# Attention and a mixture of experts: routing slots computed ahead of shares, and the last tiles one by one

## The diff under test

- The routing of a tile finds slots (rank, place, slot) before the six shares (sum, reciprocal, product); scatters wait for the slots (12 of the tile's 16 counted operations) and no longer for the share (15).
- In the last chunk, VectorE finds the first tile's slots ahead of the second tile's choice of experts. The second tile's slots, and its rank on TensorE, come one side step later than before (`after(2, 0)` in place of `after(1, 2)`). The shares of both come last.
- In the other chunks, scatters of the second tile, counts, ranks, bias additions and residual loads move by a few steps, and the zeroing of `y_hbm` moves by two steps of every four.
- The outputs of the last two experts leave one by one, not as a pair.
- The last two of the 16 final tiles are measured and normalized one by one. In the very last, VectorE adds its three weighted rows to `base` while TensorE adds its own, and then adds the two sums; TensorE's product of `base` with the identity falls away there. A tile's store is issued ahead of the next tile's normalization.

```diff
+        def outputs_at(n):
+            if n >= NI - 2:
+                return range(n, n + 1)
+            return range(n - 1, n + 1) if n >= NS and n % 2 else range(0)
...
+        FINAL = [range(t, t + 2) for t in range(0, NT - 2, 2)] + [range(t, t + 1) for t in (NT - 2, NT - 1)]
...
-                if s >= 35 and (s - 35) % 32 == 0 and (s - 35) // 32 < END:
-                    load_resid((s - 35) // 32, 0)
+                if s >= 30 and (s - 30) % 32 == 0 and (s - 30) // 32 < END:
+                    load_resid((s - 30) // 32, 0)
...
-                elif s % 4 == 2 and E <= s < E + 4 * NZ:
+                elif s % 4 == 0 and E <= s < E + 4 * NZ:
                     e.dma_start(y_pieces[(s - E) // 4], zero_hbm[:, 0:2 * C]).then_inc(d_yzero, 16)
...
             # GpSimd, chunk_end
-                yield from to(P0 + 18)
+                yield from to(P0 + 16)
                 count(c, 0)
                 yield from to(P1)
-                e.wait_ge(v_route[0], K_ROUTE * c + 15)
+                e.wait_ge(v_route[0], K_ROUTE * c + 12)
...
-                    yield from to(P1 + (24 if c < END - 1 else 48) + k)
+                    yield from to(P1 + (20 if c < END - 1 else 48) + k)
...
             # GpSimd, last_end
                 for j in range(2):
                     yield from to(after(1 + j, 2))
-                    e.wait_ge(v_route[j], K_ROUTE * c + 15)
+                    e.wait_ge(v_route[j], K_ROUTE * c + 12)
                     for k in range(TOPK):
                         scatter(c, j, k)
...
-                if s >= 38 and (s - 38) % 32 == 0 and (s - 38) // 32 < END:
-                    bias_resid((s - 38) // 32, 0)
+                if s >= 35 and (s - 35) % 32 == 0 and (s - 35) // 32 < END:
+                    bias_resid((s - 35) // 32, 0)
...
-                if s - END * H * STEPS in (28, 30):
-                    bias_resid(END, (s - END * H * STEPS - 28) // 2)
+                if s - END * H * STEPS in (31, 33):
+                    bias_resid(END, (s - END * H * STEPS - 31) // 2)
...
             # VectorE, last_end
+                for j, choice, slots in ((0, after(0, 1), after(0, 2)), (1, after(0, 2), after(2, 0))):
+                    yield from to(choice)
+                    for part in (score_experts, choose, mark, mark_any, write_codes):
+                        part(c, j)
+                    yield from to(slots)
+                    for part in (pick_rank, find_place, find_slots):
+                        part(c, j)
+                yield from to(after(2, 1))
                 for j in range(2):
-                    yield from to(after(0, 1 + j))
-                    for part in (score_experts, choose, mark, mark_any):
+                    for part in (sum_top, share, keep_weights):
                         part(c, j)
-                yield from to(after(1, 0))
-                for j in range(2):
-                    for part in (sum_top, share, pick_rank, find_place, find_slots, keep_weights):
-                        part(c, j)
-                    yield from to(after(1, 2))
...
             # VectorE, the final tiles
+                for u in part:
+                    if u < NT - 1:
+                        e.wait_ge(p_comb, u + 1)
+                        add_got(u)
+                    else:
+                        e.wait_ge(d_got[u % NG], 16 * (u // NG + 1))
+                        add_got(u)
+                        e.wait_ge(p_comb, u + 1)
+                        e.wait_ge(v_acc, ACC * u + ACC)
+                        e.tensor_tensor(base[:, u, :], comb(u), base[:, u, :], ALU.add).then_inc(v_acc, 1)
...
             # TensorE, last_end
                 rank(c, 0)
-                yield from to(after(1, 2))
+                yield from to(after(2, 0))
                 rank(c, 1)
```

More of the change, by code:

```diff
@@ L254, in build @@
                 takes += [("down", n)]
-            elif n >= NS and n % 2:
-                takes += [("down", n - 1), ("down", n)]
+            takes += [("down", i) for i in outputs_at(n)]
         place_of = {take: i for i, take in enumerate(takes)}
@@ L326, in y_pair @@
         def y_pair(n):
-            return NS + 2 * ((n - NS) // 2) + 2
+            return n + 1 if n == NI - 2 else NS + 2 * ((n - NS) // 2) + 2
         def x_piece(i):
@@ L437, in load_up @@
             elif g == NB - 1:
-                e.wait_ge(v_route[1], K_ROUTE * END + 15)
+                e.wait_ge(v_route[1], K_ROUTE * END + 9)
             else:
@@ L453, in build, with measured @@
         ACC = TOPK - BY_PE
+        FINAL = [range(t, t + 2) for t in range(0, NT - 2, 2)] + [range(t, t + 1) for t in (NT - 2, NT - 1)]
+        part_of = {u: n for n, part in enumerate(FINAL) for u in part}
+        def measured(n):
+            return 2 * n + 2 + 2 * (FINAL[n].stop)
         def sync(e):
@@ L672, in chunk_end @@
                 scatter(c, 0, 5)
-                yield from to(P1 + 18)
+                yield from to(P1 + 16)
                 count(c, 1)
                 for k in range(0, TOPK, 2):
-                    yield from to(P1 + (24 if c < END - 1 else 48) + k)
+                    yield from to(P1 + (20 if c < END - 1 else 48) + k)
                     if k == 0:
-                        e.wait_ge(v_route[1], K_ROUTE * c + 15)
+                        e.wait_ge(v_route[1], K_ROUTE * c + 12)
                     scatter(c, 1, k)
@@ L735, in gpsimd @@
                 side_step(jobs)
-                if n >= NS and n % 2:
-                    if n == NS + 1:
+                for i in outputs_at(n):
+                    if i == NS:
                         e.wait_ge(d_yzero, 16 * NZ)
[L739 to L747, removed]
+                    g, y = i - NS, i % NY
+                    e.wait_ge(v_rowat, 2 * g + 2)
+                    for t in range(2):
+                        y_made(e, g, t)
+                        e.indirect_dma_start(
+                            y_hbm, bass.IndirectOffsetOnAxis(row_at[:, 2 * g + t:2 * g + t + 1], 0),
+                            y_out[y][:, t, :], None, bounds_check=T * TOPK - 1,
+                            oob_is_err=False).then_inc(d_y[y], 16)
                 side_step(jobs)
-            def final_root(t):
-                e.wait_ge(v_fin, 6 * (t // 2) + 6)
-                e.tensor_tensor(f_rstd[:, t:t + 2], f_mv[:, t:t + 2, 1], half_neg[:, :].to_broadcast([P, 2]),
+            for n, part in enumerate(FINAL):
+                tiles = slice(part.start, part.stop)
+                e.wait_ge(v_fin, measured(n))
+                e.tensor_tensor(f_rstd[:, tiles], f_mv[:, tiles, 1], half_neg[:, :].to_broadcast([P, len(part)]),
                                 ALU.pow).then_inc(g_froot, 1)
[L754 to L759, removed]
+                e.wait_ge(g_froot, 2 * n + 1)
+                e.tensor_tensor(f_shift[:, tiles], f_shift[:, tiles], f_rstd[:, tiles], ALU.mult).then_inc(g_froot, 1)
         def scalar(e):
@@ L815, in flip_x1 @@
                 if j and c < END:
-                    e.wait_ge(v_route[0], K_ROUTE * c + 15)
+                    e.wait_ge(v_route[0], K_ROUTE * c + 9)
                 elif c and not j:
-                    e.wait_ge(v_route[1], K_ROUTE * (c - 1) + 15)
+                    e.wait_ge(v_route[1], K_ROUTE * (c - 1) + 9)
                 e.activation(routing_of(c, j).x1_t[:, :, :], bank_of(c, j)[:, :].rearrange("p (k q) -> p k q", k=KC),
@@ L912, in scalar @@
                 side_step(jobs)
[L913 to L920, removed]
+                for i in outputs_at(n):
+                    e.wait_ge(p_down, y_pair(i))
+                    y_free(e, i)
+                    halves = slice(1 - i % 2, 2)
+                    e.activation(y_out[i % NY][:, halves, :],
+                                 slot_of_take("down", i)[:, :].rearrange("p (t n) -> p t n", t=2)[:, halves, :],
+                                 ACT.Copy).then_inc(a_y, 1)
                 side_step(jobs)
@@ L932, in normalize_out @@
             def normalize_out(u):
-                e.wait_ge(g_froot, u - u % 2 + 2)
+                e.wait_ge(g_froot, 2 * part_of[u] + 2)
                 e.activation(base[:, u, :], base[:, u, :], ACT.Identity, bias=f_shift[:, u:u + 1],
@@ L943, in scalar @@
                     make_diag(u)
+                if u >= 4:
+                    store_out(u - 4)
                 if 3 <= u < NT + 3:
                     normalize_out(u - 3)
-                if u >= 4:
-                    store_out(u - 4)
         def diag(u, k):
@@ L1079, in mark_any, with write_codes @@
                                 ALU.max).then_inc(done, 1)
-            def sum_top(c, j):
-                own, done, at = routing_of(c, j), v_route[j], K_ROUTE * c
+            def write_codes(c, j):
                 e.scalar_tensor_tensor(
[L1084 to L1094, removed]
+                    out=sent_of_chunk(c, j)[:, C:WITH].bitcast(U32), in0=routing_of(c, j).top_f[:, :],
```

(68 more changed lines are left out.)

## The program it belongs to

```python
x = layernorm(x + attention(x))                 # 8 heads, softmax(q k / sqrt(8)) v, then Wo
shared = silu(x @ g_s) * (x @ y_s) @ w_shared_down
scores = sigmoid(x @ w_gate)                    # 64 experts
w, e = top_k(scores, 6); w = w / w.sum(-1)      # shares
pos = place of (token, choice) in its expert's list, in order of tokens; dropped at 256 and above
x_disp[e, pos] = x                              # 64 x 256 rows
y = (silu(x_disp @ gate_e) * (x_disp @ up_e)) @ w_down
out = layernorm(x + shared + sum_k w_k * y[e_k, pos_k])
```

## Where the time went without the edit

| what | value |
| --- | --- |
| median of three runs | 1345.26 us |
| the profiled execution: its time, its span | 1344.09 us, 1342.4 us |
| busy TensorE, VectorE, ScalarE, GpSimd | 1267.6, 1060.6, 910.0, 536.1 us |
| TensorE busy from 290 to 420 us (attention) | 127.59 of 130 us |
| TensorE busy from 940 to 1040 us (last chunk's routing, shared tiles), granted clock | 87.31 of 100 us, 0.95 |
| TensorE busy from 1100 to 1200 us (experts), share of the DMA engines | 93.09 of 100 us, 1.00 |
| TensorE busy from 1280 to 1343 us (last tiles), share of the DMA engines | 46.73 of 63 us, 0.84 |

### Profiler output for the unedited kernel

How to read it: one execution, slowest core, us unless ns; L and a number is a source line. 1 busy time by engine, 2 the same in 40 slices (tenths; PEclk the granted TensorE clock), 3 DMA queues, 4 the chain that set the end, 5 groups by cost and what they waited for, 6 DMA issues and landing times. The chain is left out here.

```text
span 1342.4 us, 24392 instructions
## 1 busy us (share of the span) xinstructions
PE 1267.6 (94%) x8128; PEld 1063.2 (79%) x8128; DVE 1060.6 (79%) x2020; ACT 910.0 (68%) x1639; POOL 536.1 (40%) x534
## 2 busy tenths in 40 slices
PE   7999999999999999999999999999879999999596
PEld 6888899898799799899799799799767777777232
DVE  5623788799799799889889889889667998998276
ACT  5421688788688688688688788788424676676242
POOL 0002222334424524524424424435342776777311
PEclk9999999999999999999999999999989999999799
DMA  8888366112424424424424424446647999994697
GB/s 271 283 285 282 116 222 193 46 42 84 137 67 133 141 64 134 143 62 137 142 62 137 140 64 136 134 164 197 227 152 238 351 377 371 362 335 167 245 407 294
DMA packets 103465, 253.16 MB, mean 189 GB/s; under 512 B 17315, under 2 KB 39971, under 8 KB 99888
## 3 DMA queue, kind: packets, MB, share of 16 engines
q1 hardware_dynamic: 83120, 196.79, 44.7%
q0 software_dynamic: 17920, 50.62, 9.8%
q10 hardware_dynamic: 2304, 4.20, 0.8%
HBM read 177.87 MB, written 134.91 MB: 233 GB/s over the span
## 5 line engine op out<-in xcount | busy, mean ns | idle before, releaser
L861 ACT ACTIVATE p_hi<-slot 128x512 fp32r<-128x512 f32 x512 | 279.0, 596 | 110.8 <-PE slot L1432 97.2
L701 POOL TENSOR_TENSOR p_lo<-prob,p_hi 128x512 fp32r<-128x512 f32 x128 | 166.2, 1299 | 432.5 <-ACT prob L863 431.8
L1445 PE MATMUL slot<-k_stack,q_stack 128*128 128x512 f32 x1024 | 300.5, 416 | 0.9 <-DVE p_lo L1183 0.9
L878 ACT ACTIVATE prob<-prob,row_min 128x1024 f32<-128x1024 f32 x256 | 296.6, 1159 | 0.4 <-DVE prob L1208 0.2
L1183 DVE TENSOR_TENSOR p_lo<-slot,p_hi 128x512 fp32r<-128x512 f32 x384 | 251.0, 681 | 43.2 <-ACT p_hi L861 41.1
L1470 PE MATMUL pv_acc<-p_hi,v_pair 128*128 128x256 f32 x1024 | 264.3, 291 | 4.8 <-POOL p_lo L701 3.8
L1432 PE MATMUL slot<-ident,prob 128*128 128x128 f32 x2048 | 265.4, 273 | 1.3 <-ACT prob L878 1.3
L1470 PE MATMUL pv_acc<-p_lo,v_pair 128*128 128x256 f32 x1024 | 253.9, 281 | 0.0
L1432 PEld LDWEIGHTS slot<-ident,prob 128*128 128x128 f32 x2048 | 230.0, 141 | 1.9 <-issue 1.7
L1470 PEld LDWEIGHTS pv_acc<-p_hi,v_pair 128*128 128x128 f32 x1024 | 192.7, 188 | 18.6 <-issue 8.6
L1470 PEld LDWEIGHTS pv_acc<-p_lo,v_pair 128*128 128x128 f32 x1024 | 192.8, 188 | 12.4 <-issue 3.4
(11 more groups left out here) (180 smaller groups left out, 2082.8 us busy)
## 6 DMA issues: line engine op xcount, KB each, us to landing
disp_hbm<-zero_hbm SPq DMA_DIRECT2D x64, 518.0 KB, 6.5
rows<-disp_hbm SPq DMA_DIRECT2D x64, 518.0 KB
y_hbm<-zero_hbm SPq DMA_DIRECT2D x48, 512.0 KB
got<-y_hbm SPq DMA_DIRECT2D x16, 1536.0 KB, 11.9
q_stack<-q_hbm SPq DMA_DIRECT2D x128, 128.0 KB
up_w<-in_L_ffn_w_up SPq DMA_DIRECT2D x64, 256.0 KB
down_w<-in_L_ffn_w_down SPq DMA_DIRECT2D x32, 256.0 KB
q_hbm<-q_hi SPq DMA_DIRECT2D x8, 512.0 KB, 2.7
```

The lines of the kernel that those rows point to most:

```text
L701: e.tensor_tensor(p_lo[1][:, 2:4, :], prob[:, m % 2, :, (4 * u + 2) * P:(4 * u + 4) * P], p_hi[1][:, 2:4, :].bitcast(F32), ALU.subtract).t ...
L861: e.activation(p_hi[b][:, two, :], view[:, two, :], ACT.Copy).then_inc(a_phi, 1)
L878: e.activation(keys, keys, ACT.Exp, bias=row_min[:, me % 2, j, 1:2], scale=-1.0, accum_out=row_sum[:, me % 2, j, half:half + 1]).then_inc( ...
L1445: made = e.matmul(slot[:, n * BANK:(n + 1) * BANK], qs[:, part, j * P:(j + 1) * P], k_stack[:, ms % H, keys], start=part == 0, stop=part == 1)
```

## Expected

The prediction took the change to act at two edges of a stretch that TensorE nearly fills. About 4.5 us, 3 us and 0.6 us (last outputs one by one) were summed to 8 us, giving 1337 us, range 1332 to 1342.

## Measured

New time over old: 1.0234, so slower.

The changed kernel takes 1376.58 us (median of 8 runs, 1370.6 to 1382.34), the kernel before 1344.65 us in 8 runs beside it: a ratio of 1.0234, 95% interval 1.0211 to 1.0257. It is slower by 2.3%, where 0.6% faster was predicted.

A forecast was written before the change was run, and what follows sets the result against it.

The forecast's parts named there:

- In the attention the moved steps lie on engines with slack; I count nothing.: Attention: the moved steps were claimed to sit on engines with slack, so no gain or loss was counted.
- The way to the other side: Last chunk's routing holds TensorE and lowers its clock, moved loads disturb attention heads: about 1350 us; chance of slower 0.05.
- The first edge: From attention to experts: last chunk's scatters start about 5 us sooner, net gain about 4.5 us.
- The price: Last chunk: the second tile's choice ends later, ahead of a subtraction TensorE waits for; estimated cost 1.7 us.
- the slow turns: First edge: eight TensorE turns taking 1.97 us, 1.04 elsewhere; turns and products no longer slow would give 1 to 2 us.
- the wait for reloaded rows: First edge: TensorE's 4.77 us wait for the scattered rows to be reloaded, counted as 4.8 us to gain.
- The end: Last final tiles: weighted products run beside TensorE's 2.84 us, statistics and normalization no longer queue; about 3 us less.
- The sum of the gains: Whole kernel: the gains at the edges, with nothing counted in the attention, were put at 8 us.

## Looking back

### Why the prediction was wrong

**The step that failed: "In the attention the moved steps lie on engines with slack; I count nothing."** The changed kernel is 37.7 us late at the end of the attention. TensorE runs the attention of the kernel before with 1 to 2 us of idle time in 130, so what it waits for VectorE comes on top, whatever slack VectorE has. The change made two such waits for nearly each of the 14 tiles (two in each of seven chunks), 41.0 us together:

- *The bank, 21.3 us in 14 waits.* The rank of a tile's tokens (a TensorE product into the PSUM bank `misc`) was moved two side steps forward, one step of a quarter of a head, and so into the last step of a head. At the end of that step TensorE spreads the head's reciprocals through the same bank. VectorE reads the rank only after its own subtraction and row minimum, so TensorE stands 1.5 us on average. Before, the rank fell into the first step of the next head, with three steps in hand. With VectorE's read alone half a step sooner, this wait falls to 1.0 us and the ratio to the time of the kernel before from 1.0234 to 1.0045.
- *The subtraction, 19.7 us in 13 waits.* The three small slot operations now stand at the head of a step in which GpSimd starts its own subtraction. The first, on 128x6 elements, takes 1.28 us instead of 0.16 us, and the third 0.85 us in the median instead of 0.17 us. VectorE's subtraction comes that much later, and the score product waits for the slot that it frees. With the slots alone half a step later, where the first takes 0.15 us in the median and 0.60 us at most, this wait falls to 2.0 us and the ratio to 1.0122.
- With both half steps the ratio is 0.9943, and with all of the ranking two side steps later 0.9937. So these two waits are the cause of the loss.

The first could have been seen beforehand: the code has the spread wait for the last reader of `misc`, and counting side steps (two to a step, so 14 + 15 and 38 + 15) puts both tiles' ranks into a fourth step. Of the second, the trace of the kernel before has one sign: there the third slot operation once took 1.24 us beside GpSimd, and 0.17 us in the median of 13. Putting the rank into other columns of that bank was not tried. The Trainium skill, "PSUM — Partial Sum Buffer", section "PSUM bank collisions raise a hardware error", says that two engines on one bank and the same partitions collide whatever the columns; no run here shows it.

**The way to the other side** was put as TensorE held by the last chunk's routing at a lower clock, and moved loads disturbing the heads, 1350 us, with a chance of 0.05 for slower. The loss came by another way: TensorE was held in the seven other chunks and at the full clock. It was not the loads: with the moved loads, biases, zero stores and scatters put back the ratio was 1.0311.

**The first edge, scatters of the last chunk that start sooner, about 4.5 us: the size was about right, a part of the way was not.** From the last attention product to the first gather of the final tiles the changed kernel is 4.7 us shorter. In this is the gain of the last experts' outputs leaving one by one, for which 0.6 us had been counted: GpSimd's gap of 0.88 us there is now 0.30 us. Its wait before the last chunk's first scatter fell from 5.31 to 0.82 us. The price came as said: TensorE waits 2.80 us for the subtraction behind the second tile's choice, where it had been 0.98 us, 1.8 us more against the 1.7 us estimated. Two things did not come as said. The second tile's scatters were to follow without a gap, but GpSimd waits 1.28 us for their slots, at 1025.97. And the slow turns, which were to go with the wait for reloaded rows, have moved: the eight turns behind the new wait take 1.94 us, as the eight behind the old one took 1.97 us. The granted clock is 0.93 and 0.73 in the two stretches of 10 us from 1010 to 1030 us; before it was 0.83 from 980 to 990 us and 0.66 from 1000 to 1010 us.

**The end, VectorE's last three products beside TensorE's and the last tiles one by one, about 3 us: over-sized.** From the first gather to the end it is 1.1 us less (82.5 to 81.3 us). From the start of TensorE's last products it is 1.7 us less (12.2 to 10.5 us); those start 0.6 us later after the first gather than before, and why is not shown. TensorE's 2.8 us left the path, but VectorE took its place: it must add and measure the tile before last first, so its three products for the last tile run from 1365.80 to 1368.12, behind the end of TensorE's at 1366.64, and the extra addition of 0.69 us follows.

The sum of the gains, 8 us, agrees with the 8.5 us that the change gives once the ranking is two side steps later, but in part by luck: the edges make only 5.8 us in the trace. For the rest there is a candidate in the attention that no run shows alone: TensorE's wait ahead of the output projections, 4.7 us from 170 to 940 us in the kernel before and 2.0 us with the change and the later ranking, on another chip.

### What to carry to other kernels

On an engine that is busy for 98% of a stage, a step's place is part of its cost: before moving an operation, list who next needs the bank or buffer that it holds, and what stands ahead of its last reader in that reader's queue. Slack in the reader's busy share says nothing about it. Look also at what a small operation meets on its neighbour: the same slot operation took 1.28 us at the head of a step in which GpSimd had just started, and 0.17 us at the head of one in which it met no operation of GpSimd, as with all of the ranking two side steps later. An operation that frees what the full engine wants next belongs ahead of the reader's long work, and one that only delays such work belongs behind it; here half a step of each was worth 1.9% and 1.1% of the kernel.

### What the runs showed of the hardware

A `tensor_scalar` of VectorE on 128x6 float32 lasted as long as the GpSimd subtraction that it met. The durations in ns (least, median, most) of that operation from 170 to 940 us, in the changed kernel and then in the kernel before:

```profile
L1108 DVE TENSOR_SCALAR small<-small x12: 1279/1282/1287, 299.6 to 876.6; 128x6 f32<-128x6 f32 x12
```

```profile
L1111 DVE TENSOR_SCALAR small<-small x13: 163/165/168, 303.6 to 914.2; 128x6 f32<-128x6 f32 x13
```

In one of the 12 in the changed kernel GpSimd's operation runs 1.29 us from 299.55, and VectorE's starts 0.03 us after it and ends with it (299.58 + 1.28). In the others it also starts up to 0.04 us after GpSimd's and ends within 0.03 us of its end. With only the slot operations half a step later, the same operation took 0.15 us where it met none, and 0.58 to 0.60 us in the six cases of 13 in which it met a GpSimd operation of 0.74 us. Work on 128x512 from PSUM did not stretch: VectorE's subtraction took 0.63 to 0.69 us in all of the changed kernel's attention from 170 to 940 us. The Trainium skill, "SBUF — State Buffer", section "Who interferes with whom", says that VectorE and GpSimd share a pair of SBUF ports, that a `tensor_scalar` can take it, and that "Whoever issues first gets the shared pair for the whole instruction"; the trace agrees, with 1.28 us beside GpSimd and 0.165 us without.

A `tensor_tensor` of VectorE on 128x6, the third slot operation, stretched too. In the changed kernel, from 170 to 940 us:

```profile
L1114 DVE TENSOR_TENSOR scat<-small x12: 166/846/1116, 301.0 to 878.0; 128x6 uint32<-128x6 f32 x12
```

It took 0.57 or 0.58 us in five cases, behind the start of a GpSimd operation of 0.72 us, 1.12 us in six, behind the start of one of 1.26 us, and 0.17 us in the one in which GpSimd did nothing. It ended within 0.03 us of the operation that it met.
